# Rebuilding the last two stages of a top-k cross-attention kernel with an expert layer

## What was changed

The main loops over groups keep their order, and only the end is written anew. The flag sums of the last two groups come first in TensorE's stage, ahead of the value products of an earlier group. The first layer's bias moves to free rows of the weights' tile, other tiles move, and the masks of the experts and the `down` products get other PSUM banks (the last group's weights use two banks in turn instead of three). The router chain of batches 0 to 2 is put into the slot of the last group's counts. The square roots of the norm go from ScalarE, with a reciprocal on VectorE, to GpSimd as a power of -0.5 and one correction step. The products of batches 0 and 1 stand between the weights of the last two groups.

```diff
 GpSimd
+            def deviation(b, n, eps, done):
+                var, dev, new, half = (a[:, b:b + n, :] for a in (eag_all[:, :, :, 1], estd_all, enew_all, c_half))
+                pool.tensor_scalar(var, var, eps, None, ALU.add)
+                pool.drain()
+                pool.tensor_tensor(dev, var, half, ALU.pow)
+                pool.drain()
+                pool.tensor_tensor(new, dev, dev, ALU.mult)
+                pool.drain()
+                pool.tensor_tensor(new, new, var, ALU.mult)
+                pool.drain()
+                pool.tensor_scalar(new, new, -0.5, 1.5, ALU.mult, ALU.add)
+                pool.drain()
+                pool.tensor_tensor(dev, dev, new, ALU.mult).then_inc(done, 1)
...
+            third_step(g, 0)
+            pool.wait_ge(s_st1, B - 1)
+            deviation(0, B - 1, 1e-5, s_sd1)
+            third_step(g, 1)
 ScalarE
+            counts(g, 1, 1)
+            exps(g - 2, 0, 3)
+            for b in range(B - 1):
+                heads_back(b)
+            counts(g, 2, 0)
+            exps(g - 2, 3, 6)
+            counts(g, 2, 1)
+            exps(g - 2, 6, 9)
+            for b in range(B - 1):
+                normed_T(b)
+            counts(g, 3, 0)
+            exps(g - 2, 9, 12)
+            copy_parts(g - 2, 0)
+            counts(g, 3, 1)
+            exps(g - 2, 12, 14)
+            heads_out(g - 2, 0)
+            for b in range(B - 1):
+                choice_T(b)
+
+            copy_parts(g - 2, 1)
+            heads_out(g - 2, 1)
+            exps(g - 1, 0, 12)
...
+            gelu(0)
+
+            exps(g, 0, 12)
 TensorE
+            g = NG - 1
+            values_of(g - 3, 1)
+            add_parts(g - 3, 1)
+            marks(g - 2)
+            exps(g - 2, 0, 3)
+            for b in range(B - 1):
+                heads_back(b)
+            exps(g - 2, 3, 6)
+            for b in range(B - 1):
+                project(b)
+            exps(g - 2, 6, 9)
+            values_of(g - 2, 0)
+            for b in range(B - 1):
+                normed_T(b)
+            exps(g - 2, 9, 12)
+            for b in range(B - 1):
+                route(b)
+            add_parts(g - 2, 0)
+            exps(g - 2, 12, 14)
+            for b in range(B - 1):
+                choice_T(b)
+
+            marks(g - 1)
+            mask(0, 0)
+            values_of(g - 2, 1)
+            bias(0)
+            add_parts(g - 2, 1)
+            up_pair(0, 0)
+            exps(g - 1, 0, 3)
+            up_pair(0, 1)
+            exps(g - 1, 3, 6)
+            up_pair(0, 2)
+            exps(g - 1, 6, 9)
+            values_of(g - 1, 0)
+            exps(g - 1, 9, 12)
+            add_parts(g - 1, 0)
+            exps(g - 1, 12, 14)
+            up_pair(0, 3)
+            values_of(g - 1, 1)
+            mask(1, 0)
+            add_parts(g - 1, 1)
+
+            marks(g)
+            bias(1)
+            up_pair(1, 0)
+            exps(g, 0, 9)
+            values_of(g, 0)
+            exps(g, 9, 12)
+            add_parts(g, 0)
+            exps(g, 12, 14)
+            up_pair(1, 1)
+            values_of(g, 1)
...
 VectorE
+            g = NG - 1
...
+            for b in range(B - 1):
+                divide(b)
+            candidates(2)
+            select(g - 1, 3)
+            for b in range(B - 1):
+                residual(b)
+            candidates(3)
+            order(g - 1)
+            for b in range(B - 1):
+                norm(b)
+
+            select(g, 0)
+            for b in range(B - 1):
+                choose(b)
+            candidates(0)
+            fetch(g - 1)
+            select(g, 1)
+            verify(g - 1)
+            for k in range(G):
+                mask(g - 1, k)
+            dve.drain()
+            tokens(0, 0)
+            candidates(1)
+            select(g, 2)
+            tokens(0, 1)
```

More of the change, by code:

```diff
@@ L195, in build @@
         xb = each(T)
[L196 to L199, removed]
+        ecnT, x1, xn2, xnT2 = (each(T, 3) for _ in range(4))
+        picks = carve(NE * P)[0:NE, :]
+        picks_b = carve(NE * P // 2, BF16)[0:NE, :]
+        rz, emx = each(QT * H), each(QT)
+        est, elog, eone = (tiles(each(QT * n)) for n in (6, NE, NE))
+        eag_all = carve(B * QT * 2).rearrange("p (b t s) -> p b t s", b=B, t=QT)
+        estd_all, enew_all, c_half = (carve(B * QT).rearrange("p (b t) -> p b t", b=B) for _ in range(3))
+        eag = [eag_all[:, b, :, :] for b in range(B)]
+        estd = [estd_all[:, b, :] for b in range(B)]
         assert used[0] <= 3 * G * NK
         carve_from(0)
-        for a in (ecn, ecnT, x1, xn2, xnT2):
+        for a in (ecnT, x1, xn2, xnT2):
             a += each(T, 1)
+        ecn = x1
+        xm = each(2 * T, 2)
         wfs = carve(NI // P * D).rearrange("p (c d) -> p c d", c=NI // P)
-        b1s = carve(NI)
         hT = [carve(NI * QT).rearrange("p (c q) -> p c q", c=NI // P) for _ in range(2)]
@@ L325, in build, with bank_x, emptied @@
         ps_heads = ps[:, 7, L:L + QT * VD]
+        XL = 2 * XN * (NG - 1)
+        def bank_x(x):
+            return 4 + (x % XB if x < XL else x % (XB - 1))
+        def emptied(x):
+            return max([v + 1 for v in range(max(0, x - 2 * XB), x) if bank_x(v) == bank_x(x)], default=0)
         def ps_x(x):
-            return ps[:, 4 + x % XB, :]
+            return ps[:, bank_x(x), :]
         def ps_bad(g):
             return ps_x(g * 2 * XN)[0:1, 0:G + 1]
-        CHAIN = [0, 1, 2, 6]
-        UP = [0, 4, 0, 4]
+        CHAIN = [0, 1, 2, 4]
+        UP = [0, 2, 0, 2]
         def ps_chain(b):
@@ L471, in _ @@
+            for s in range(NG):
+                if s + 1 < NG:
                     stacked(2 * s + 2)
                     stacked(2 * s + 3)
-                if not on[5]:
-                    epilogue_loads(s)
-                if on[1]:
+                else:
+                    first_layer()
+                if s >= 1:
                     highest(s - 1)
-                if s == NG:
-                    sp.wait_ge(s_x, 2 * XN * (NG - 2))
-                    sp.dma_start(picks, picks_in).then_inc(s_epk, 16)
+            sp.wait_ge(s_msk, G * (NG - 2))
@@ new lines, in _ @@
+            for b in range(B):
+                sp.dma_start(xb[b].rearrange("p (n d) -> p n d", n=QT),
+                             x[b * T:b * T + T, :].rearrange("(n p) d -> p n d", p=P)).then_inc(s_ex, 16)
+            sp.dma_start(picks, picks_in).then_inc(s_epk, 16)
+            highest(NG - 1)
+            sp.wait_ge(s_msk, G * (NG - 1))
+            sp.dma_start(wfs, Wf.rearrange("(c p) d -> p c d", p=P)).then_inc(s_wf, 16)
+            sp.wait_ge(s_msk, G * NG)
+            for dst, src in ((bfb, bf), (gab, gamma), (beb, beta)):
+                sp.dma_start(dst, src.rearrange("(a d) -> a d", a=1).broadcast_to([P, D])).then_inc(s_late, 16)
@@ L642, in _ @@
                                        vec.unsqueeze(1).broadcast_to([P, QT, D]), ALU.add).then_inc(s_ads, 1)
+            pool.wait_ge(s_st0, B)
+            for s in range(1, NG):
+                g = s - 1
+                first_step(g, 0)
+                first_step(g, 1)
+                after_first(g)
+                second_step(g, 0)
+                second_step(g, 1)
+                after_second(g)
+                third_step(g, 0)
+                third_step(g, 1)
+                highest(g)
+                if g >= 1:
+                    judge(g - 1)
+            g = NG - 1
+            first_step(g, 0)
+            first_step(g, 1)
+            after_first(g)
+            second_step(g, 0)
+            second_step(g, 1)
+            after_second(g)
+            pool.wait_ge(s_ex, 16 * B)
+            pool.memset(c_half, -0.5)
+            for h in range(B):
+                pool.tensor_tensor(xb[h].rearrange("p (n d) -> p n d", n=QT),
+                                   xb[h].rearrange("p (n d) -> p n d", n=QT),
+                                   bob[:].unsqueeze(1).broadcast_to([P, QT, D]), ALU.add).then_inc(s_exb, 1)
+            third_step(g, 0)
+            pool.wait_ge(s_st1, B - 1)
+            deviation(0, B - 1, 1e-5, s_sd1)
+            third_step(g, 1)
+            pool.wait_ge(s_epk, 16)
+            pool.tensor_copy(picks_b, picks).then_inc(s_epb, 1)
+            highest(g)
+            judge(g - 1)
+            judge(g)
+            pool.wait_ge(s_late, 48)
+            for h in range(B - 1):
+                shifted(h)
+            pool.wait_ge(s_st1, B)
+            deviation(B - 1, 1, 1e-5, s_sd1)
+            pool.wait_ge(s_xn, B)
+            shifted(B - 1)
+            for h in range(B):
+                pool.wait_ge(s_st2, h + 1)
+                deviation(h, 1, 1e-12, s_sd2)
         @block.scalar
@@ L729, in gelu @@
                     act.activation(hT[h][:, c, :], ps_up(h, c), ACT.Gelu).then_inc(s_gl, 1)
[L731 to L762, removed]
+            def counts(g, r, h):
+                for k in range(h * QT, h * QT + QT):
+                    count(g, r, k)
```

(231 more changed lines are left out.)

220 lines of the change are left out of this document (52 added, 168 removed).

## What the kernel has to compute

```python
# x (4, 256, 128), ctx (4, 1601, 128); 16 heads of 8; each query keeps its 800 highest scores
x = x + attention(layernorm(x, eps=1e-5), ctx)      # softmax over the kept scores only
h = layernorm(x, eps=1e-5).reshape(-1, 128)
expert_idx = argmax(h @ Wr.T)                       # one of 8 experts for each token
inter = 0
for e in range(8):
    inter += (expert_idx == e)[:, None] * gelu(h @ W1[e] + b1[e])     # 128 -> 512
y = inter @ Wo + bo + h                             # 512 -> 128
out = x + (y - mean(y)) * rsqrt(var(y) + 1e-12) * gamma + beta
```

## Baseline

| | |
|---|---|
| time, median of three runs | 1371.95 us (1371.55 to 1375.23) |
| the profiled execution: its own time, its span | 1375.08 us, 1373.3 us |
| busy: TensorE, VectorE, ScalarE, GpSimd | 69%, 83%, 81%, 54% of the span |
| granted TensorE clock, mean | 0.634 |

### Profiler output for the unedited kernel

The page is one execution under the profiler, slowest core; times in us unless marked ns, Lnnn a source line. Parts: engine busy times, 40 slices in busy tenths (PEclk is TensorE's granted clock), DMA queues, the critical chain, the costliest instruction groups (busy, mean ns, idle before and its releaser), DMA issues. The chain is left out here.

```text
span 1373.3 us, 21954 instructions
## 1 busy us (share of the span) xinstructions
PE 944.6 (69%) x6024; PEld 563.4 (41%) x6024; DVE 1135.4 (83%) x3247; ACT 1110.0 (81%) x1676; POOL 737.3 (54%) x2074
## 2 busy tenths in 40 slices
PE   5852266677777777777777777646677777668996
PEld 4630133333443444333334333323333333446675
DVE  2756989999999999999999999799999999945132
ACT  1328899999999999999999999949999999951321
POOL 3005756666666666666666666665666666620100
PEclk9965555655555555555555555556655666658698
DMA  4630111111111111111111111101111113110000
GB/s 131 219 126 9 16 17 17 17 17 17 17 17 17 17 18 17 17 17 17 17 17 17 17 17 16 17 9 18 17 17 17 17 17 70 17 10 1 7 4 12
DMA packets 74137, 37.43 MB, mean 27 GB/s; under 512 B 44660, under 2 KB 67320, under 8 KB 73992
## 3 DMA queue, kind: packets, MB, share of 16 engines
q1 hardware_dynamic: 73992, 35.84, 13.7%
HBM read 27.95 MB, written 7.87 MB: 26 GB/s over the span
## 5 line engine op out<-in xcount | busy, mean ns | idle before, releaser
L680 ACT ACTIVATE signs<-arena,trial 128x1601 int8<-128x1601 f32 x512 | 830.1, 1631 | 41.5 <-POOL trial L586 30.0
L912 PE MATMUL ps<-qst,kst 74*128 74x256 bf16 (+1 forms) x832 | 305.6, 377 | 196.7 <-DVE drop L1479 124.0
L915 PE MATMUL ps<-ident_b,drop 128*128 128x128 bf16 (+1 forms) x1664 | 310.0, 289 | 0.0
L1272 DVE MAX8 cand<-y 128x8 f32<-128x228 f32 (+1 forms) x896 | 279.8, 383 | 10.1
L1452 DVE TENSOR_SCALAR_CACHE_REDUCE arena<-ps,shift 128x1601 f32<-128x1601 f32 x128 | 240.0, 1875 | 20.3 <-PE ps L962 13.7
L691 ACT ACTIVATE arena<-ps 128x512 f32<-128x512 f32 (+1 forms) x448 | 221.0, 562 | 41.2 <-PE ps L915 40.9
L962 PE MATMUL ps<-kst,qst 72*128 72x512 bf16 (+1 forms) x512 | 192.1, 528 | 88.4 <-DVE arena L1452 85.0
L531 POOL TENSOR_SCALAR trial<-sgn,nunit,base 128x1 f32<-128x1 f32 x128 | 89.8, 712 | 302.6 <-ACT signs L680 302.6
L1266 DVE SCALAR_TENSOR_TENSOR y<-arena,trial 128x1601 f32<-128x1601 f32 x128 | 240.9, 1882 | 7.3 <-ACT signs L680 5.1
L915 PEld LDWEIGHTS ps<-ident_b,drop 128*128 128x128 bf16 (+1 forms) x1664 | 225.1, 135 | 40.5
L930 PE MATMUL ps<-arena,V_all 128*9 128x256 f32 (+1 forms) x1664 | 215.1, 608 | 33.8 <-ACT heads_q L706 33.1
(11 more groups left out here) (187 smaller groups left out, 1153.6 us busy)
## 6 DMA issues: line engine op xcount, KB each, us to landing
kst<-k_parts SPq DMA_DIRECT2D x192, 75.0 KB
k_parts<-arena SPq DMA_DIRECT2D x12, 400.2 KB, 4.2
arena<-in_ctxT SPq DMA_DIRECT2D x4, 800.5 KB
arena<-in_ctx SPq DMA_DIRECT2D x4, 768.0 KB
qst<-q_parts SPq DMA_DIRECT2D x192, 12.0 KB
q_parts<-arena SPq DMA_DIRECT2D x36, 64.0 KB, 1.6
qst<-tops SPq DMA_DIRECT2D x128, 0.5 KB
V_all<-in_W SPq DMA_DIRECT2D x1, 1536.0 KB
```

Source lines behind the costliest of these rows:

```text
L680: act.activation(signs[:, k, :], S_at(g, k), ACT.Sign, bias=trial[:, col(t)], scale=-1.0, accum_out=sgn[r % 2][:, col(t)]).then_inc(s_cnt[ ...
L912: pe.matmul(ps_x(x)[0:m, q:q + L], kst[0:3 * PART + 2, n % HR, c * P:c * P + m], qst[0:3 * PART + 2, n % HR, :], start=True, stop=False)
L915: mm = pe.matmul(ps_x(x)[0:m, q + t * P:q + t * P + P], drop[h * QT + t][:, c * P:c * P + m], ident_b[:], start=False, stop=(t == QT - 1))
L1272: dve.max(cand[:, k, 8 * i:8 * i + 8], y[k % 2][:, i * SEG:e])
```

## Measured

The kernel now needs 1.6% less time.

The changed kernel takes 1351.18 us (median of four runs, 1349.92 to 1354.38) against 1373.24 us for the kernel before in the same comparison: a ratio of 0.9842 (95% interval 0.9818 to 0.9867), 22 us or 1.6% faster. In the comparisons of the experiments the kernel before had medians of 1367.4 to 1369.3 us, which would put the gain at 16 to 18 us; the changed kernel itself was not run again there. The profiled execution took 1354.38 us, its span is 1352.6 us against 1373.3 us.

The account below looks back on a forecast made before the run. TensorE was taken to bound the end: 127 us of work, 4 us of waits and a 2 us later start end at 1350 instead of 1362.65, plus perhaps 1 us from the clock; forecast 1358.5 us, 8 in 10 between 1349 and 1370.

Parts of the forecast that it names:

- TensorE bounds the end: After the expert layer's last matmul at 1362.65 only about 10.7 us remain; time falls only by filling TensorE's idle time or a higher clock.
- the store tail: Activation, sums and store after the last expert matmul, about 10.7 us, were to stay level despite GpSimd's root.
- 17.7 us of idle time: Between 1217 and 1362.65 TensorE was idle 17.7 of 145.65 us, much of it through the flag sums; 4 us would remain.
- The stretch begins 2 us later: The stretch from 1217 to the last expert matmul was to start 2 us later, the router chain now standing ahead of the flags.
- strongest way to a slower kernel: ScalarE's last counts and the flags stall 10 us each, not 6 or less; end at 1377 us; slower given 0.10.
- 127 us of matmuls remain: From 1217 to the last expert matmul: 128.0 us busy, about 5.7 of router matmuls out, about 4.6 of value products in.
- The clock term: Granted clock, 0.62 in the end's first stretch against 0.86 in its last, may give 1 us more.
- 13.6 us of saving: Forecast saving at the end: about 12.6 us from ending at 1350 instead of 1362.65, and perhaps 1 us from the clock.

## Afterwards

### Why the prediction held, and which term was wrong by far

The main cause: TensorE sets the end of this kernel, and the change gave it work where it had waited. The flag sums (TensorE adds up the rows that GpSimd flagged, and VectorE's masks wait for them) of the last group but one stand ahead of value products in its queue, and expert products stand among the weights of the last two groups. TensorE's stretch from the flag sums of the last group but one to the last expert product became 25.3 us shorter (145.7 to 120.5 us), half of it less waiting (17.7 to 5.1 us idle) and half of it matmuls that ran at a higher granted clock (0.89 instead of 0.79). 5.3 us were given back, 4.7 ahead of the flag sums and 0.6 in the tail. With the expert products alone put back behind the weights, the trace of the end was 10.3 us longer, 4.8 of them idle time and 5.6 longer matmuls in that stretch. All lengths below are from the traces, counted from one milestone, the first transpose of batch 0's heads, up to which the work is the same in both kernels. The forecast was 1358.5 us in a range of 1349 to 1370; 1351.2 us were measured.

- **TensorE bounds the end, the store tail behind its last product stays level.** Held. The tail went from 10.65 to 11.25 us, and a wait of 5.0 us put into TensorE's fullest stretch made the end 5.5 us longer.
- **17.7 us of idle time, of which 4 would be left.** Held nearly: 5.1 us were left.
- **The stretch begins 2 us later because the router chain now stands ahead of the flag sums.** Too small: 4.7 us. ScalarE's last counts began 27.4 us after the milestone instead of 17.0 us. The residual sums waited 5.96 us on VectorE for GpSimd, which adds the output bias to x only after its step of the search; ordering, norm and transposes followed from there, and ScalarE stood 12.83 us. The forecast's strongest way to a slower kernel was two stalls of 10 us each; one came at that size. A second stall of that size ahead of the flag sums did not come, and they were 4.7 us late.
- **127 us of matmuls remain, and the clock gives perhaps 1 us.** This step failed. 115.3 us of matmuls remained. The router matmuls moved out and the value products moved in nearly cancel, as forecast; from the milestone to the last expert product, where both kernels do the same matmuls, TensorE is busy 12.3 us less (148.4 to 136.1). In this pair of traces the clock term was 12 us and not 1. The forecast had read a clock of 0.62 in one stretch of the end and 0.86 in another, and priced only the idle time between them.
- **How the sum came out.** 13.6 us of saving were forecast, and 19.9 us lie between the two traces from the milestone on. The clock term was short by 10.7 us, and 2.7 us of the later start, 1.1 us of the waits left and 0.6 us of the tail went the other way. So the forecast had the direction and the idle time from its working, and the time inside the range, near its fast end, from errors that in part cancelled.
- **How sure the clock's share is.** The trace of the kernel before is a long execution (1375.08 us, where the median was 1373.2 us in the first comparison and 1368.2 us beside most of the experiments), and its faster runs have a higher mean clock: 0.643 at 1358.14 us, 0.630 at 1377.22 us. So the 12 us hold for these two executions, and for the medians the share may be smaller by some us.
- **Which part of the change does it.** With the flag sums alone moved in the kernel before it took 1356.4 us instead of 1368.2, and 13.0 of the 16.4 us that its trace is shorter from the milestone to the last product were shorter matmuls. With all of the change but those sums the trace is 2.8 us longer than with all of it (and the kernel took 1356.7 us, a gap of 5.6 that the trace doesn't bear out in full); with all but the placing of the expert products it is 10.3 us longer (1362.6 us). So the parts are no sum. Both keep TensorE at work behind the flag sums, and once the products are there, the earlier sums add little; that reading fits the traces but is argued from them. The router chain's move and the roots on GpSimd were not tried alone.
- **What the clock answers to.** Behind a wait that was filled nearly whole, or made, the clock answered. With 17 extra matmuls whose result nobody reads in two waits of the kernel before, the value products that follow took 1.89 instead of 3.57 us, at a clock of 1.00 instead of 0.50. With 41 of them in the changed kernel's 9.8 us wait ahead of the router's transposes, transposes and routing ran at 1.00 instead of 0.67; with 26, which left 3.75 us of that wait, the transposes took 1.71 us, as without. Behind a wait of 5.0 us put into the fullest stretch the clock was 0.62, and the products took 5.90 instead of 3.72 us. But none of this carried far: 41 extra matmuls raised the clock only up to the next wait, of 2.78 us, behind which it was 0.50 with and without them, and the added wait took away a slow interval 6 us later, for 0.5 us of net cost. The Trainium skill, "TensorE: Matmul & The Clock Gate", "Part 1: The HAM clock gate", says that the throttled state is the default and that activity releases it. By that rule a fuller TensorE should run faster. The trace agrees right behind the filled waits (1.00 instead of 0.67, and 1.00 instead of 0.50). It doesn't in the changed kernel's fullest stretch, where TensorE had been busy without a gap for 35 us and the clock still fell (0.67 from 1319.20 to 1324.44). Nor does the busy share of a whole stretch tell its clock: busy 88% of it, TensorE had 0.79 in the kernel before and 0.87 with the flag sums alone moved.
- **What filling is worth in time is open.** 41 extra matmuls in four waits of the kernel before shortened its trace by 7.0 us against that long execution, but its median by only 0.2%, which isn't clear of nothing.
- **The roots on GpSimd.** One batch's root takes 2.5 us in the tail (1346.21 to 1348.66), in place of a ScalarE root of 0.30 us, a reciprocal of 0.17 us and, for the first, a table load of 1.28 us. The Trainium skill, "ScalarE: Activation LUTs", section "What ACT_TABLE_LOAD costs", has 1283 ns for the load, and the rows of the kernel before agree. Ahead of the flag sums the root of three batches takes 3.2 us (1202.45 to 1205.62), within the 4.7 us that these come later.

### What to carry to other kernels

Where TensorE sets the end, price the work that is left at both of its clocks. The same 48 weights' matmuls had a mean of 355 ns in the kernel before and 274 ns in the changed one, and over the whole end shorter matmuls came to 12.3 us in this pair of traces, against 8.3 us of less waiting. Interleave independent products with steps that wait for masks or exponentials, and send small results that another engine stands for ahead of bulk work; the two overlapped here and did not add. And compare ends from a milestone that both kernels have: here the unchanged part alone moved by 8 us between executions. Check, too, where the traced execution stands among the runs of its kernel.

### What the runs showed of the hardware that was not expected

- In the changed kernel TensorE was busy without a gap from 1284 us on, and two products that otherwise took 3.72 us took 5.41 us at 1319.20, at a clock of 0.67; the kernel before has the same at 1319.54, behind a gap of 0.56 us. With 5.0 us of waiting put in front, the slow products were those right behind the wait and the later ones were not slow. Whether one took the other's place by cause isn't shown.
- 41 extra matmuls, done at 9.42 us in a row, held the granted clock at 1.00 until the next wait, of 2.78 us. Behind that the value products and the bias took 3.58 and 3.78 us at 0.50, as without them.
- Single runs of the kernel before spread from 1358 to 1377 us and their mean granted clock from 0.644 to 0.628. Those of the changed kernel spread from 1349.9 to 1354.4 us; its traces from the milestone on (with and without extra matmuls) agree within 0.2 us.
